# Layer-0 experts on 39 dispatched tiles of 128 pairs, the expert of a tile by register

**Profile.** One profiled execution on the slowest core, in us unless ns is written; L12 is line 12 of the kernel. 1 busy time (PEld: TensorE's weight loads), 2 busy tenths in 40 slices (PEclk: granted clock), 3 DMA queues, 4 the chain that ended last, 5 costly groups with the idle time before them and its releaser, 6 DMA issues.

```text
span 2560.1 us, 41172 instructions
## 1 busy us (share of the span) xinstructions
PE 1909.2 (75%) x15847; PEld 1511.2 (59%) x16010; DVE 1457.4 (57%) x3183; ACT 864.4 (34%) x1635; POOL 400.9 (16%) x291
## 2 busy tenths in 40 slices
PE   4996788676666699997997463948888888848933
PEld 3885677455555567665776352636666665637722
DVE  5885877666665444443665404653535445547765
ACT  2552433311111233222654112624434434323422
POOL 1111111111111100020111251331111111102200
PEclk9998877788887799998999586969998888869966
DMA  9000000200000000001000115000000000000000
GB/s 223 10 0 1 1 0 0 66 1 0 0 0 0 10 1 0 0 1 38 8 5 3 31 33 127 10 1 1 1 0 0 0 0 0 1 4 8 6 1 17
DMA packets 65604, 38.87 MB, mean 15 GB/s; under 512 B 20247, under 2 KB 61031, under 8 KB 65255
## 3 DMA queue, kind: packets, MB, share of 16 engines
q1 hardware_dynamic: 63975, 34.96, 5.7%
q0 software_dynamic: 1536, 2.62, 0.4%
HBM read 34.17 MB, written 5.51 MB: 15 GB/s over the span
## 4 chain that ended last, share of the span: by engine, by line
PE 50%; DVE 27%; ACT 9%; issue 6%; POOL 2%; SPq 2%; DVEq 1%; DMA 1%; ACTq 0%; POOLq 0%
PE PS L2254 5%; PE PTP L1499 4%; PE RING L2254 3%; PE RING L901 3%; PE RING L1483 3%; PE PTP L2254 3%; PE PS L1487 2%; PE TPS L2254 2%; PE PS L191 2%; DVE rs L361 2%; PE OPS L252 2%; ACT work_arena L322 2%; PE RING L235 2%; PE OPS L2254 2%; SPq L790 2%
## 5 line engine op out<-in xcount | busy, mean ns | idle before, releaser
L391 POOL TENSOR_TENSOR work_arena<-work_arena,rs 128x1024 f32<-128x1024 f32 (+1 forms) x64 | 109.2, 1706 | 745.6 <-DVE rs L368 571.5
L1536 ACT ACTIVATE work_arena<-RING,QS 112x512 f32<-112x512 f32 x128 | 87.9, 687 | 224.4 <-PE PS L1487 224.4
L252 PE MATMUL OPS<-arena_b,work_arena 128*128 128x128 f32 x896 | 138.3, 320 | 22.4 <-ACT work_arena L306 22.4
L252 PEld LDWEIGHTS OPS<-arena_b,work_arena 128*128 128x128 f32 x896 | 128.3, 229 | 40.9 <-ACT work_arena L306 27.7
L1573 DVE SCALAR_TENSOR_TENSOR work_arena<-PS,QS,work_arena 112x512 f32<-112x512 f32 x128 | 95.8, 750 | 98.6 <-ACT work_arena L1536 98.4
L901 PE MATMUL RING<-xT,arena_b 128*128 128x128 f32 x1024 | 140.7, 296 | 4.9 <-ACT xT L283 3.6
L901 PEld LDWEIGHTS RING<-xT,arena_b 128*128 128x128 f32 x1024 | 133.6, 211 | 8.8 <-ACT xT L283 5.4
L1483 PE MATMUL RING<-work_arena,arena_a 128*112 128x512 bf16 x384 | 108.7, 393 | 29.5 <-DVE work_arena L1573 18.4
L2585 POOL TENSOR_TENSOR arena_b<-work_arena,arena_b 128x256 f32<-128x256 f32 x64 | 54.9, 883 | 478.1 <-ACT work_arena L2396 478.1
L1499 PEld LDWEIGHTS PTP<-arena_a,work_arena 112*128 112x128 f32 x1024 | 118.5, 192 | 2.8
L1499 PE MATMUL PTP<-arena_a,work_arena 112*128 112x128 f32 x1024 | 118.9, 275 | 0.0
(11 more groups left out here) (482 smaller groups left out, 4562.0 us busy)
## 6 DMA issues: line engine op xcount, KB each, us to landing
arena_a<-in_L_ffn_w SPq DMA_DIRECT2D x2, 1792.0 KB, 20.3
cx<-in_ctx SPq DMA_DIRECT2D x48, 64.0 KB, 1.8
expert_rows<-in_const_zeros SPq DMA_DIRECT2D x1, 2048.0 KB, 17.6
arena_b<-in_L_ffn_experts_inter SPq DMA_DIRECT2D x1, 2048.0 KB, 10.5
arena_a<-in_L_ffn_experts_out SPq DMA_DIRECT2D x8, 256.0 KB, 4.8
work_arena<-expert_rows SPq DMA_DIRECT2D x8, 256.0 KB, 5.0
arena_a<-in_L_ffn_w SPq DMA_DIRECT2D x8, 224.0 KB, 7.5
arena_b<-in_L_xattn_W_fused SPq DMA_DIRECT2D x1, 1088.0 KB, 5.6
```

The costliest lines, as they stand in the source:

```text
L252: ins = p.matmul(m.OPS[:, 0:128], l, r, start=(k == 0), stop=(k == len(mats) - 1))
L391: g.tensor_tensor(Pv, Pv, bk(rs), ALU.mult).then_inc(ev["probs"].sem, 1)
L1536: s.activation(m.SG[0:kf, c % 2, :], src, ACT.Silu, scale=scales[0][0:kf, 4 * e + c:4 * e + c + 1])\
```

**Old kernel.**

| | before |
|---|---|
| median of 3 runs (lowest, highest) | 2560.09 us (2555.13, 2569.85) |
| the profiled execution: its time, its span | 2562.07 us, 2560.1 us |
| TensorE busy, mean granted clock | 1909.2 us (75%), 0.852 of full speed |
| VectorE, ScalarE, GpSimd busy | 1457.4, 864.4, 400.9 us |
| layer-0 feed-forward, from the routing scores to the context tile of the next attention | about 852 to 1189 us |
| layer-1 feed-forward, from the routing scores to the first context tile of layer 2 | about 1423 to 1574 us |

**Reference program.**

```python
hn = rms(h, g2).reshape(T, D)                      # T = 2048 tokens, D = 128
probs = softmax(hn @ w_gate.T)
tv, ti = top_k(probs, 2)
tv = tv / sum(tv, axis=-1, keepdims=True)
rw = zeros((T, 8)).at[arange(T)[:, None], ti].set(tv)
for e in range(8):                                 # F = 448 hidden units
    up = silu(hn @ qgroup(w1[e]).T) * (hn @ qgroup(w3[e]).T)
    moe = moe + rw[:, e:e + 1] * (up @ qgroup(w2[e]).T)
return h + moe
```

**Modification.** The layer-0 experts work on pairs of a token and an expert. VectorE counts the pairs of each expert, rounds each count up to whole tiles of 128 and places the 4096 pairs on 39 tiles; TensorE reads the number of a tile's expert into a register and addresses the weights with it. GpSimd gathers the rows of a tile from device memory and scatters its results, which are read back and added with their routing weights, one half of that on ScalarE. The weights are float32 and carry their scale, which is multiplied in where the rounding is taken off; two separate multiplications are gone. In layer 1 the gather of expert e+3 stands ahead of the scatter of expert e, half of the add-back moves to ScalarE, and the loads of layers 2 and 3 stand ahead of the read-back.

```diff
@@ clip_blocks
-            v.tensor_scalar(blocks, blocks, MAGIC, None, ALU.subtract).then_inc(own.sem, own.one())
+            v.scalar_tensor_tensor(blocks, blocks, MAGIC, QS[:, bass.ds(QN * i, QN)].unsqueeze(2).to_broadcast([P, QN, P]),
+                                   ALU.subtract, ALU.mult).then_inc(own.sem, own.one())
...
@@ experts (removed)
-            parts = [m.X3[:, k, :] for k in range(3)] if scales else [XGT[:, :]]
...
-                        for k in range(len(parts)):
-                            ins = p.matmul(m.RING[0:kf, bank:bank + 512], w_in(e, c), parts[k],
-                                           start=(k == 0), stop=(k == len(parts) - 1))
-                        if w_gate is not None:
-                            for k in range(len(parts)):
-                                ins = p.matmul(m.PS[0:kf, bank:bank + 512], w_gate(e, c), parts[k],
-                                               start=(k == 0), stop=(k == len(parts) - 1))
...
-                    for i in range(GROUP):
-                        for c in range(4):
-                            ins = p.matmul(m.PTP[:, (e % 2) * 512 + i * P:(e % 2) * 512 + (i + 1) * P],
-                                           m.UTE[0:kf, e % 2, c, i * P:(i + 1) * P], w_out(e, c),
-                                           start=(c == 0), stop=(c == 3))
-                    ins.then_inc(ev["down"].sem, 1)
...
-        experts(KF, lambda e, c: w1T[:, e * F0 + c * KF:e * F0 + (c + 1) * KF],
-                lambda e, c: w3T[:, e * F0 + c * KF:e * F0 + (c + 1) * KF],
-                lambda e, c: w2T[0:KF, e, c, :], m.gains[:, 4:5],
-                norm_rms, 4, XIN, scales=(QS[:, AT_W1:AT_W3], QS[:, AT_W3:AT_W2]))
...
+        NS0 = TILES0
+        XS0 = QALL[:, AT_W3:AT_W3 + NS0, :]
...
+        def place_pairs(v):
...
+            v.tensor_tensor(CH0, SEL[:, 0, :], SEL[:, 1, :], ALU.add).then_inc(s_chosen, 1)
...
+            texp = m.R1[:, 512:512 + NS0]
+            then(v.tensor_reduce(texp, CMP0, AX.X, ALU.add))
+            v.tensor_scalar(TEXP, texp, float(E - 1), None, ALU.min).then_inc(s_listed, 1)
...
+            v.tensor_scalar(FROM0, row, 0.0, None, ALU.max).then_inc(s_listed, 1)
+            v.tensor_tensor(TO0, pair, spare0, ALU.add).then_inc(s_listed, 1)
...
+        def store_rows0(q):
+            q.wait_ge(s_r["normed"], n_rows0)
+            q.dma_start(rows1.rearrange("(t p) d -> p t d", p=P), m.ROUTE_XN.rearrange("p (t d) -> p t d", d=D))\
+                .then_inc(s_rows, 16)
+        prog["sp"].append(store_rows0)
+        def move_pairs(g):
+            g.wait_ge(s_rows, 16)
+            g.wait_ge(s_listed, 3)
+
+            def gather(j):
+                g.indirect_dma_start(XS0[:, j, :], None, rows1[:, :],
+                                     bass.IndirectOffsetOnAxis(ap=FROM0[:, j:j + 1], axis=0)).then_inc(s_moved[j % 4], 16)
+
+            def scatter(j):
+                g.wait_ge(ev["summed"].sem, f0["summed"] + j + 1)
+                g.indirect_dma_start(back0[:, :], bass.IndirectOffsetOnAxis(ap=TO0[:, j:j + 1], axis=0),
+                                     XS0[:, j, :], None).then_inc(s_scattered, 16)
+            for j in range(3):
+                gather(j)
+            for j in range(NS0):
+                if j + 3 < NS0:
+                    gather(j + 3)
+                scatter(j)
+        prog["pool"].append(move_pairs)
+
+        def pairs_pe(p):
+            expert = {}
+
+            def turn_rows(j):
+                p.wait_ge(s_moved[j % 4], 16 * (j // 4 + 1))
+                if j >= 1:
+                    p.wait_ge(ev["group_T"].sem, f0["group_T"] + j)
+                p.transpose(m.TPS[:, 0:P], XS0[:, j, :], m.ident[:, :]).then_inc(ev["group_turned"].sem, 1)
+
+            def up(j):
+                u = j % 2
+                e = expert[j] = p.value_load(TEXP[0:1, j:j + 1], min_val=0, max_val=E - 1)
+                p.wait_ge(ev["group_T"].sem, f0["group_T"] + j + 1)
+                if j >= 2:
+                    p.wait_ge(ev["silued"].sem, f0["silued"] + j - 1)
+                    p.wait_ge(ev["hidden"].sem, f0["hidden"] + j - 1)
+                for bank, w in ((m.RING, w1T), (m.PS, w3T)):
+                    p.matmul(bank[:, 512 * u:512 * u + F0], XE0[:, u, :], w[:, bass.ds(e * F0, F0)], start=True, stop=True)\
+                        .then_inc(ev["up"].sem, 1)
+
+            def turn_hidden(j):
+                u = j % 2
+                p.wait_ge(ev["hidden"].sem, f0["hidden"] + j + 1)
+                if j >= 2:
+                    p.wait_ge(s_hidden_kept, j - 1)
+                for c in range(CF):
+                    ins = p.transpose(m.PTP[0:KF, 512 * u + c * P:512 * u + (c + 1) * P], HID0[:, u, c * KF:(c + 1) * KF],
+                                      m.ident[:, :])
+                ins.then_inc(s_hidden_turned, 1)
+
+            def down(j):
+                u = j % 2
+                e = expert[j]
+                p.wait_ge(s_hidden_kept, j + 1)
+                if j >= 1:
+                    p.wait_ge(ev["summed"].sem, f0["summed"] + j)
+                for c in range(CF):
+                    ins = p.matmul(m.OPS[:, 0:P], HT0[0:KF, u, c * P:(c + 1) * P],
+                                   w2T[0:KF, bass.ds(e, 1), c, :].rearrange("p a d -> p (a d)"),
+                                   start=(c == 0), stop=(c == CF - 1))
+                ins.then_inc(ev["down"].sem, 1)
+            p.wait_ge(s_listed, 3)
+            turn_rows(0)
+            turn_rows(1)
+            up(0)
+            for j in range(NS0):
+                if j + 2 < NS0:
+                    turn_rows(j + 2)
+                if j + 1 < NS0:
+                    up(j + 1)
+                turn_hidden(j)
+                if j:
+                    down(j - 1)
+            down(NS0 - 1)
+
+        def pairs_act(s):
+            def keep_turned(j):
+                s.wait_ge(ev["group_turned"].sem, f0["group_turned"] + j + 1)
+                if j >= 2:
+                    s.wait_ge(ev["up"].sem, f0["up"] + 2 * (j - 1))
+                s.activation(XE0[:, j % 2, :], m.TPS[:, 0:P], ACT.Identity, scale=m.gains[:, 4:5])\
+                    .then_inc(ev["group_T"].sem, 1)
+
+            def keep_hidden(j):
+                s.wait_ge(s_hidden_turned, j + 1)
+                if j >= 2:
+                    s.wait_ge(ev["down"].sem, f0["down"] + j - 1)
+                s.activation(HT0[0:KF, j % 2, :], m.PTP[0:KF, 512 * (j % 2):512 * (j % 2) + 512], ACT.Copy)\
+                    .then_inc(s_hidden_kept, 1)
+            keep_turned(0)
+            keep_turned(1)
+            for j in range(NS0):
+                u = j % 2
+                s.wait_ge(ev["up"].sem, f0["up"] + 2 * j + 1)
+                if j >= 2:
+                    s.wait_ge(ev["hidden"].sem, f0["hidden"] + j - 1)
+                s.activation(SG0[:, u, 0:F0], m.RING[:, 512 * u:512 * u + F0], ACT.Silu).then_inc(ev["silued"].sem, 1)
+                if j + 2 < NS0:
+                    keep_turned(j + 2)
+                if j:
+                    keep_hidden(j - 1)
+            keep_hidden(NS0 - 1)
...
+        def pairs_dve(v):
+            own = Own(v, m.own_dve)
+
+            def keep(j):
+                v.wait_ge(ev["down"].sem, f0["down"] + j + 1)
+                v.tensor_copy(XS0[:, j, :], m.OPS[:, 0:P]).then_inc(ev["summed"].sem, 1)
+            v.scalar_tensor_tensor(X[:, :], XIN[:, :], m.tg[:, 4:5], X[:, :], ALU.mult, ALU.add).then_inc(own.sem, own.one())
+            for j in range(NS0):
+                u = j % 2
+                v.wait_ge(ev["silued"].sem, f0["silued"] + j + 1)
+                v.wait_ge(ev["up"].sem, f0["up"] + 2 * j + 2)
+                if j >= 2:
+                    v.wait_ge(s_hidden_turned, j - 1)
+                v.tensor_tensor(HID0[:, u, 0:F0], m.PS[:, 512 * u:512 * u + F0], SG0[:, u, 0:F0], ALU.mult)\
+                    .then_inc(ev["hidden"].sem, 1)
+                if j >= 2:
+                    keep(j - 2)
+            keep(NS0 - 2)
+            keep(NS0 - 1)
...
+        def fetch_back0(q):
+            q.wait_ge(s_scattered, 16 * NS0)
+            r = back0[0:2 * B * S, :].rearrange("(k t p) d -> p k t d", k=2, p=P)
+            for g in range(NG):
+                for k in range(2):
+                    q.dma_start(YB0[:, k, GROUP * g:GROUP * g + GROUP, :], r[:, k, GROUP * g:GROUP * g + GROUP, :])\
+                        .then_inc(s_back[g], 16)
...
@@ move_rows (layer 1)
             for e in range(E):
-                scatter(e)
                 if e + 3 < E:
                     gather(e + 3)
+                scatter(e)
         prog["pool"].append(move_rows)
...
+        def scale_second(s):
+            for g in range(NG):
+                s.wait_ge(s_back[g], 64)
+                for i in range(GROUP):
+                    t_ = GROUP * g + i
+                    ins = s.activation(YB[:, 1, t_, :], YB[:, 1, t_, :], ACT.Copy, scale=WK[:, 1, t_:t_ + 1])
```

(210 more changed lines are left out.)

151 lines of the change are left out of this document (7 added, 144 removed).

**Forecast.** TensorE was taken to bound layer 0's experts before, a chain after: 37 us ahead, 358 of loop, some 22 behind, 417 where it was 337, 80 more. Less 12, 7 and 3, this gave 2,615 us, range 2,540 to 2,700.

**Outcome.** The kernel now needs 3.4% more time.

The changed kernel took 2648.64 us (median of 4 runs, 2645.39 to 2653.86) against 2562.74 us (2555.13 to 2569.85) for the kernel before: 1.0338 times as long, 95% interval 1.0302 to 1.0374. The profiled execution's span is 2645.3 us against 2560.1, so 85.2 us more.

| stretch | before, us | after, us | difference |
|---|---|---|---|
| start of the span to the scale of layer 0's routing norm | 837.7 | 843.3 | +5.7 |
| to the routing scores | 14.3 | 17.4 | +3.2 |
| layer-0 experts, to the issue of the next context tile | 337.2 | 437.7 | +100.4 |
| layer-1 attention and routing, to the exponential | 235.0 | 235.1 | +0.1 |
| layer-1 experts, to the last scatter's landing | 111.2 | 98.5 | -12.7 |

What follows compares the result with a forecast made beforehand.

Steps and rivals of the forecast that it cites:

- a chain in the place of a busy engine: Layer-0 experts: a chain of about 9.5 us an iteration replaces TensorE busy for 283 of 312 us.
- Eviction, scatter's issue and gather from issue to landing: Layer-0 loop, TensorE idle each iteration: eviction and handover 0.5 us, scatter's issue 1.0 and gap 0.3, gather 2.8.
- TensorE needs 4.9 us a tile: Layer-0 loop: up matmuls 2.7 us, four down matmuls 1.0, five transposes about 1.2; 190 us for 39 tiles.
- 358 were forecast: Layer-0 loop: about 9.5 us an iteration, 350 us for 37, 358 with filling and draining.
- 27 us of dispatch and seven more, and 3 to land: Ahead of the layer-0 loop: ranking and dispatch 27 us, seven for 39 tiles and counts, 3 to land; 37 us.
- 22 of read-back and add-back: Behind the layer-0 loop: read-back and add-back take some 22 us, as in layer 1.
- 3 us come back from scaling folded elsewhere: Separate scaling multiplications are folded elsewhere, which was to save 3 us.
- 12 us from the loads of layer 2: Layer 2 no longer waits for a context tile behind the other loads; some 12 us saved.
- 7 from layer 1's earlier gathers: Layer-1 experts: gathers issued earlier were to save 7 us.
- strongest rival: Layer-0 loop: gathers land ahead of need, loop 190 us, whole near 2,450 us; faster by over 0.5% was given 0.20.

Runs made afterwards that it cites:

- the three runs that share this edit: The changed kernel with seven gathers ahead (2386.27 us), with four ahead (2457.36 us, one run), and with each tile's expert a constant (2639.03 us).
- the run without it: The kernel before with two parts alone: layer 1's gathers ahead of the scatters, and layers 2 and 3's loads ahead of the read-back; 2534.51 us, 0.9879 of before.

**Why the prediction was right, and where a term was mis-sized.**

The measured outcome is 1.0338 times the time before, and its main cause is a closed chain on GpSimd's instruction list. The gather of tile k stands behind the scatter of tile k-4, and that scatter waits for the last matmul of the iteration just ahead of the one that needs tile k. So the tiles pass one after another, about 10.1 us each, and the loop takes 378 us. With the gathers issued seven tiles ahead instead of three, and nothing else changed, the kernel took 2386.3 us: 262 us less than the changed kernel and 7% less than the kernel before. With four ahead it took 2457.4 us in the one run there is. The forecast was 2,615 us, and the changed kernel took 2648.6. The terms of the forecast add up to 2,618, which was rounded down to 2,615 without a reason.

Point by point, each step of the prediction and what was measured:

- *TensorE, not the dispatch, bound the kernel before; the change puts a chain in the place of a busy engine.* Right. TensorE's busy share in the loop fell from 283 of 312 us to 199 of 378, and no other engine was busy for over 72 us.
- *Eviction, scatter's issue and gather from issue to landing add 4.6 us to each iteration with TensorE idle.* Right: 0.30 and 0.27 for eviction and handover, 0.98 and 0.30 for the scatter and the gap, 2.5 to 2.6 for the gather make 4.4 us. The Trainium skill, "DMA: Bandwidth & Descriptors", "Anatomy of one DMA — SWDGE (gpsimd) path", gives a transfer on this path a fixed part of about 2.0 us that does not grow with its size. The trace agrees as far as it goes, with medians of 2.2 us for the scatters and 2.6 for the gathers of 64 KB.
- *TensorE needs 4.9 us a tile.* Mis-sized: 5.7 us from the landing of the rows to the last down matmul. The estimate of 2.7 us for the two up matmuls was scaled from layer 1's, some of which ran at each level of the clock (two of them took 2.13 us together at a granted clock of 0.50, and two 1.08 at 1.00); in the loop both run at the lower one, 1.2 GHz (granted clock 0.50), in 3.35 us. The register's 0.39 us was not priced. This made the loop 378.6 us where 358 were forecast, and these 20.6 us are the larger part of the 33.6 that the forecast lacked.
- *Ahead of the loop 27 us of dispatch and seven more, and 3 to land; behind it 22 of read-back and add-back.* The sums are right, 36.9 and 22.2 us, the first with some luck. From the exponential to the first gather it took 28.8 us instead of 34, to the landing 5.2 instead of 3 (that gather's issue alone 2.46), and 2.8 us from the scores to the exponential had been left out.
- *3 us come back from scaling folded elsewhere.* Wrong. The stretch ahead of the routing scores is 8.8 us longer instead. A multiplication of 2.8 us is gone from the chain, as forecast. But the multiply by the scale now sits in the rounding of the weights on VectorE, 1.09 us where the instruction it replaces took 0.63, in each of the 16 steps of layer 0's second attention: 7.4 us more. That attention ends 12.4 us later in the changed kernel, and 8.7 to 9.9 later in the three runs that share this edit, while it came within 0.2 us in the run without it. The scale of the routing norm is then ready 5.7 us later, 3.4 to 5.2 in the three runs, and within 0.4 in the run without the edit. No run took this edit alone. The sixteen norms behind it take 6.66 us instead of 3.2, as mask work of GpSimd now falls among them. The ten norms ahead of its start took 2.0 us in all; of the six beside it three took 2.0, 1.1 and 1.1 us, and the first of these began as an instruction of 1.98 us started on GpSimd. In the run with seven gathers ahead the mask work began behind the fifteenth norm, and all sixteen took 4.95 us.
- *12 us from the loads of layer 2 and 7 from layer 1's earlier gathers.* Right in kind, and the second too small: 13.0 and 12.7 us; the first includes the half of the add-back moved to ScalarE. These 5.7 us of surplus hid part of what the loop and the scaling cost beyond the forecast. With the two parts alone the kernel took 2534.5 us, 0.9879 of before (0.9841 to 0.9918).
- *If the gathers land ahead of need, the loop is TensorE's 190 us and the whole ends near 2,450 us.* The mechanism of this strongest rival is what the longer lead brings about. Its price was too high: with seven gathers ahead TensorE no longer waits, the granted clock is 0.99, the upper level, and a tile costs 2.94 us, so that the loop is about 120 us.

**What to carry to other kernels.**

When work is cut down to tiles that an in-order queue must fetch, follow one tile around the ring: fetch, compute, evict, store, next fetch. If the store that waits for a result stands ahead of the fetch that the next iteration needs, the latencies add up once for each tile, and less arithmetic need not make the loop faster: here TensorE's busy time fell from 283 to 199 us and the loop took 66 us longer. Count how many iterations lie between the store that a fetch stands behind and the use of what it fetches. Here one tile more of lead was worth 191 us (a single run), and four more 262. Look also at what stands behind the wait in the list of the engine that waits: in this kernel it was work of earlier tiles that could have gone ahead. No run tried that order.

**What the runs showed of the hardware.**

- TensorE's clock turns a wait into more than its length. In the loop as changed, with TensorE idle for 4.4 us of every 10.1, the granted clock averaged 0.68, and the two up matmuls after each wait took 1.86 and 1.49 us at a granted clock of 0.50, 1.2 GHz. With seven gathers ahead, where TensorE doesn't wait, it was 0.99, and the same two took 0.75 us each, at 2.4 GHz. So of the 7.2 us by which an iteration became shorter with the longer lead, 4.4 were the wait, about 1.5 the clock under the up matmuls (twice 1.49 less 0.75), and 0.76 the register's gap with the 0.37 us by which it lengthens the first of them. The Trainium skill, "TensorE: Matmul & The Clock Gate", "HAM oscillation — how this bites in real kernels", describes a kernel whose wait for a transfer ahead of each tile makes every tile start cold; the trace agrees, with 1.49 us for a matmul that takes 0.75 at the upper level.
- With the expert of each tile a constant and so without a register to read, the gap of 0.39 us ahead of the up matmuls was gone and they ended earlier. The clock then rose only among the matmuls behind them (granted clock 0.62 over the transposes of hidden units and the down matmuls, where it had been 0.97), which took 0.75 us more. An iteration stayed at about 10.2 us.
- Reading a tile's expert into a register and addressing by it left a gap of 0.39 us where TensorE had been waiting, and no gap in the chain where it was kept busy, with seven gathers ahead.
- VectorE's norms of 128 x 128 values followed one another every 0.2 us with GpSimd idle, and single ones took up to 2.0 us while GpSimd's mask instructions ran.
